# Strided attention over tokens sorted by residue, with a new order of steps and twelve constant matmuls ahead of the first one

## The diff under test

Three things. First, in stage E, XT is written by ScalarE with its tokens sorted by their residue modulo 4, so that every read of keys or values with a step of 4 becomes a contiguous one, one of 8 or 16 becomes a read with a step of 2 or 4, and the attention output is put back in the old order when it is copied out. Second, the four lists of steps are replaced. Third, twelve bf16 matmuls of constants, 128x128 by 128x512 each, stand ahead of TensorE's first step and write a bank that is not yet in use.

```diff
+START_FILLERS = 12
 ORDER_PE = """
-0:xt.A.1 0:h1.A.0.1 0:xt.A.0 0:h2.A.0.1 0:gc.A.0 0:gc.A.1 0:h3.A.0.1 0:gc.A.2 0:h1.A.0.0 0:tf.A.0.1 0:h2.A.0.0
-1:xt.A.0 0:h3.A.0.0 0:tf.A.0.0 0:h1.A.1.1 0:h1.A.1.0 0:h2.A.1.1 1:h1.A.0.0 1:xt.A.1 0:h2.A.1.0 0:h3.A.1.1 0:h3.A.1.0
...
+0:xt.A.1 0:xt.A.0 0:h1.A.0.1 0:gc.A.0 0:h1.A.0.0 0:h2.A.0.1 0:gc.A.1 0:gc.A.2 0:h3.A.0.1 0:h2.A.0.0 0:h3.A.0.0
+0:tf.A.0.1 1:xt.A.1 0:tf.A.0.0 0:h1.A.1.1 0:h1.A.1.0 0:h2.A.1.1 0:h2.A.1.0 0:h3.A.1.1 1:xt.A.0 0:tf.A.1.1 0:h3.A.1.0
...
 ORDER_DVE = """
-0:stats.A.1 0:normal.A.1 1:stats.A.0 0:stats.A.0 0:normal.A.0 0:prepare.A 1:stats.A.1 1:normal.A.0 0:mix.A.0.1
...
+0:stats.A.0 0:stats.A.1 0:normal.A.1 0:prepare.A 0:normal.A.0 1:stats.A.1 1:stats.A.0 1:normal.A.1 1:normal.A.0
...
 def tile_of_keys(columns, stride, t):
+    n = columns.shape[1] // 4
     if stride > 4:
-        return columns[:, ::stride]
-    return columns[:, (0, 2, 1, 3)[t]::4]
+        return columns[:, 0:n:stride // 4]
+    own = (0, 2, 1, 3)[t]
+    return columns[:, n * own:n * own + n]
...
                             elif m == 0:
                                 parts = [(dst.rearrange("p (a b c) -> p a b c", a=2, b=2),
-                                          XT[:, q, f, :].rearrange("p (c b a) -> p a b c", a=2, b=2))]
+                                          XT[:, q, f, :].rearrange("p (b a c) -> p a b c", a=2, b=2))]
                             else:
-                                parts = [(dst[:, at:at + T // step], XT[:, q, f, 0:T:step])
+                                parts = [(dst[:, at:at + T // step], XT[:, q, f, 0:P:step // 4])
                                          for at, step in ((0, 4), (P, 8), (P + 64, 16))]
...
+                ones = ident_twice[:, 0:P].unsqueeze(1).broadcast_to([P, TT, P])
+                for _ in range(START_FILLERS):
+                    pe.matmul(ps[:, SUM_BANK, :].rearrange("p (t k) -> p t k", t=TT), ident_twice[:, 0:P], ones,
+                              start=True, stop=True, skip_group_check=True)
...
                     dst = XT[:, q, :, tokens(h)]
-                    if s in ("B", "D", "E", "F"):
+                    if s == "E":
+                        n = HALF // 4
+                        own = XT[:, q].rearrange("p f (r c) -> p f c r", r=4)[:, :, n * h:n * h + n]
+                        last = act.activation(own, src.rearrange("p f (c r) -> p f c r", r=4), ACT.Copy)
+                    if s in ("B", "D", "F"):
                         last = act.activation(dst, src, ACT.Copy)
...
-                    freed(act.activation(AO[:, q, :], src, ACT.Copy), "sum", s, q, g)
+                    dst = AO[:, q, :]
+                    if s == "E":
+                        dst, src = dst.rearrange("p (c r) -> p c r", r=4), src.rearrange("p (r c) -> p c r", r=4)
+                    freed(act.activation(dst, src, ACT.Copy), "sum", s, q, g)
```

More of the change, by code:

```diff
@@ L48 @@
[L48 to L82, removed]
@@ new lines @@
+1:tf.A.0.0 1:h3.A.0.1 0:kvt.B 0:content.B.0 0:turn.B.0.k 1:tf.A.0.1 0:turn.B.0.q 0:turn.B.1.k 0:turn.B.1.q
+0:content.B.1 0:v.B 1:h1.A.1.1 1:h2.A.1.1 1:h1.A.1.0 0:max.B.0.0 1:h2.A.1.0 1:h3.A.1.1 0:max.B.0.1 1:tf.A.1.1
+1:h3.A.1.0 0:max.B.0.2 1:tf.A.1.0 0:shift.B.0 0:turn.B.2.k 0:exp.B.0.0 0:exp.B.0.1 1:h1.A.2.1 0:turn.B.2.q 0:max.B.1.0
+1:h2.A.2.1 1:h1.A.2.0 0:max.B.1.1 1:h3.A.2.1 1:h2.A.2.0 1:tf.A.2.1 1:h3.A.2.0 0:max.B.1.2 0:sum.B.0.0 0:sum.B.0.1
+0:shift.B.1 1:tf.A.2.0 0:exp.B.0.2 1:back.A.1 0:turn.B.3.k 0:exp.B.1.0 0:sum.B.0.2 1:back.A.0 0:exp.B.1.1 0:turn.B.3.q
@@ new lines @@
+0:max.B.2.0 0:sum.B.1.0 0:exp.B.1.2 1:xt.B.0 0:max.B.2.1 0:sum.B.1.1 0:divide.B.0 0:max.B.2.2 0:sum.B.1.2 0:shift.B.2
+1:xt.B.1 0:divide.B.1 0:exp.B.2.0 1:latent.B 0:sum.B.2.0 0:exp.B.2.1 0:exp.B.2.2 1:kvt.B 0:max.B.3.0 1:turn.B.0.q
+0:sum.B.2.1 0:sum.B.2.2 0:max.B.3.1 0:divide.B.2 1:content.B.0 0:max.B.3.2 1:turn.B.0.k 0:shift.B.3 1:turn.B.1.k 1:v.B
+0:exp.B.3.0 0:exp.B.3.1 0:exp.B.3.2 0:sum.B.3.0 0:sum.B.3.1 1:turn.B.1.q 0:sum.B.3.2 0:divide.B.3 0:att.B.1
+1:max.B.0.0 0:proj.B.1 0:att.B.0 1:max.B.0.1 1:content.B.1 1:max.B.0.2 0:proj.B.0 1:shift.B.0 1:turn.B.2.k 1:exp.B.0.0
@@ new lines @@
+0:xt.C.1 1:turn.B.2.q 1:max.B.1.0 0:xt.C.0 0:h1.C.0.1 1:max.B.1.1 0:h1.C.0.0 0:h2.C.0.1 1:max.B.1.2 0:h2.C.0.0
+0:h3.C.0.0 0:h3.C.0.1 0:gc.C.0 1:shift.B.1 0:gc.C.1 1:exp.B.0.1 0:tf.C.0.1 0:gc.C.2 1:sum.B.0.0 1:exp.B.0.2
+1:sum.B.0.1 1:exp.B.1.0 1:turn.B.3.k 0:h1.C.1.1 1:max.B.2.0 1:sum.B.0.2 0:h2.C.1.1 0:tf.C.0.0 1:max.B.2.1 1:turn.B.3.q
+1:exp.B.1.1 0:h3.C.1.1 1:sum.B.1.0 1:exp.B.1.2 1:divide.B.0 0:h1.C.1.0 1:max.B.2.2 1:sum.B.1.1 0:h2.C.1.0 1:shift.B.2
+1:sum.B.1.2 0:h3.C.1.0 0:tf.C.1.1 0:tf.C.1.0 1:exp.B.2.0 0:h1.C.2.1 1:divide.B.1 0:h1.C.2.0 1:max.B.3.0 0:h2.C.2.1
@@ new lines @@
+1:max.B.3.1 0:h3.C.2.1 0:h2.C.2.0 0:tf.C.2.1 1:max.B.3.2 0:h3.C.2.0 0:tf.C.2.0 1:exp.B.2.1 1:shift.B.3 1:sum.B.2.0
+0:back.C.1 0:back.C.0 1:exp.B.2.2 1:sum.B.2.1 1:exp.B.3.0 1:sum.B.2.2 0:xt.D.1 1:exp.B.3.1 0:xt.D.0 0:inner.D.1
+0:inner.D.0 1:sum.B.3.0 1:exp.B.3.2 1:sum.B.3.1 0:relu.D.1.1 0:relu.D.0.0 1:divide.B.2 1:sum.B.3.2 0:relu.D.0.1
+0:relu.D.0.2 0:relu.D.1.2 1:divide.B.3 0:relu.D.0.3 0:relu.D.1.0 1:att.B.1 0:relu.D.1.3 1:att.B.0 0:mout.D.0
+0:mout.D.1 1:proj.B.0 1:proj.B.1 0:xt.E.0 0:xt.E.1 0:content.E.1 1:xt.C.0 0:content.E.0 1:xt.C.1 1:h1.C.0.0 1:h1.C.0.1
@@ new lines @@
+1:gc.C.0 1:h2.C.0.0 1:h2.C.0.1 1:h3.C.0.0 1:gc.C.1 0:max.E.3.0 1:gc.C.2 1:h3.C.0.1 1:tf.C.0.0 1:tf.C.0.1 0:shift.E.3
+0:max.E.2.0 1:h1.C.1.0 1:h1.C.1.1 1:h2.C.1.0 1:h2.C.1.1 1:h3.C.1.0 1:h3.C.1.1 0:shift.E.2 1:tf.C.1.0 0:exp.E.3.0
+0:part.E.0 0:max.E.1.0 1:tf.C.1.1 0:part.E.1 0:max.E.1.1 0:v.E 1:h1.C.2.1 0:max.E.0.0 0:shift.E.1 1:h2.C.2.1
+1:h1.C.2.0 0:max.E.0.1 1:h3.C.2.1 1:h2.C.2.0 1:tf.C.2.1 0:max.E.0.2 1:h3.C.2.0 1:tf.C.2.0 0:sum.E.3.0 1:relu.D.0.1
+1:back.C.1 0:exp.E.1.0 1:back.C.0 0:divide.E.3 0:exp.E.2.0 0:exp.E.1.1 0:sum.E.2.0 1:xt.D.0 1:xt.D.1 0:max.E.0.3
@@ new lines @@
+1:inner.D.0 1:inner.D.1 1:relu.D.0.3 1:relu.D.1.3 0:shift.E.0 0:exp.E.0.0 0:sum.E.1.0 1:relu.D.1.1 1:relu.D.0.2
+0:divide.E.2 0:sum.E.1.1 1:mout.D.0 1:relu.D.1.2 1:mout.D.1 0:exp.E.0.1 0:sum.E.0.0 0:exp.E.0.2 0:sum.E.0.1
+0:exp.E.0.3 1:xt.E.1 0:divide.E.1 1:xt.E.0 0:sum.E.0.2 1:content.E.1 0:sum.E.0.3 0:divide.E.0 1:part.E.0 0:att.E.0
+0:att.E.1 1:part.E.1 0:proj.E.0 0:proj.E.1 1:content.E.0 1:v.E 1:max.E.3.0 0:xt.E2.0 1:relu.D.1.0 0:xt.E2.1
+1:shift.E.3 1:max.E.2.0 0:up.1.0 1:exp.E.3.0 0:up.0.0 1:shift.E.2 1:sum.E.3.0 1:relu.D.0.0 1:exp.E.2.0 0:up.0.1
@@ new lines @@
+0:up.0.2 1:divide.E.3 1:max.E.1.0 0:up.0.3 1:max.E.1.1 0:up.1.1 1:max.E.0.0 1:shift.E.1 0:down.0 1:max.E.0.1 0:up.1.2
+1:max.E.0.2 0:up.1.3 1:max.E.0.3 0:down.1 1:exp.E.1.0 1:shift.E.0 1:sum.E.2.0 1:exp.E.1.1 1:sum.E.1.0 1:divide.E.2
+1:sum.E.1.1 1:exp.E.0.0 1:exp.E.0.1 1:sum.E.0.0 1:exp.E.0.2 0:xt.F.0 1:sum.E.0.1 0:relu.F.0.2 0:inner.F.0 0:relu.F.1.1
+0:xt.F.1 1:exp.E.0.3 1:divide.E.1 0:relu.F.1.0 0:inner.F.1 1:sum.E.0.2 1:sum.E.0.3 0:relu.F.1.2 1:divide.E.0 1:att.E.1
+0:relu.F.0.3 1:att.E.0 1:proj.E.1 0:relu.F.0.1 0:mout.F.0 1:proj.E.0 1:xt.E2.1 0:relu.F.0.0 1:up.1.0 1:up.1.1
@@ L85 @@
+1:relu.F.0.2 1:xt.E2.0 0:relu.F.1.3 1:up.1.2 1:relu.F.0.1 1:up.1.3 1:up.0.0 1:up.0.1 1:down.1 1:up.0.2 1:up.0.3
+1:down.0 0:mout.F.1 1:relu.F.0.0 1:xt.F.1 1:inner.F.1 1:xt.F.0 1:relu.F.1.2 1:inner.F.0 1:relu.F.1.1 1:relu.F.1.3
+1:relu.F.0.3 1:relu.F.1.0 1:mout.F.0 1:mout.F.1
 """
 ORDER_DVE = """
-0:stats.A.1 0:normal.A.1 1:stats.A.0 0:stats.A.0 0:normal.A.0 0:prepare.A 1:stats.A.1 1:normal.A.0 0:mix.A.0.1
-1:normal.A.1 0:mix.A.0.0 0:mix.A.1.0 0:mix.A.1.1 0:mix.A.2.0 0:mix.A.2.1 0:back.A.0 0:back.A.1 0:stats.B.0 0:stats.B.1
@@ L89 @@
[L89 to L98, removed]
@@ L114 @@
-1:mout.F.1
+0:stats.A.0 0:stats.A.1 0:normal.A.1 0:prepare.A 0:normal.A.0 1:stats.A.1 1:stats.A.0 1:normal.A.1 1:normal.A.0
+0:mix.A.0.1 0:mix.A.0.0 0:mix.A.1.1 0:mix.A.1.0 0:mix.A.2.1 0:mix.A.2.0 0:back.A.0 0:back.A.1 0:stats.B.0 0:stats.B.1
+0:normal.B.1 0:normal.B.0 0:latent.B 0:kvt.B 1:mix.A.0.0 0:content.B.0 0:turn.B.0.k 0:turn.B.0.q 0:turn.B.1.k
+1:mix.A.0.1 0:turn.B.1.q 0:content.B.1 0:max.B.0.0 0:max.B.0.1 0:max.B.0.2 0:shift.B.0 1:mix.A.1.0 1:mix.A.1.1
+0:turn.B.2.k 0:max.B.1.0 0:turn.B.2.q 0:max.B.1.1 0:max.B.1.2 1:mix.A.2.1 0:shift.B.1 1:mix.A.2.0 0:turn.B.3.k
@@ new lines @@
+1:back.A.1 1:back.A.0 1:stats.B.0 1:stats.B.1 0:max.B.2.0 1:normal.B.0 0:turn.B.3.q 0:max.B.2.1 0:divide.B.0
+0:max.B.2.2 1:normal.B.1 0:shift.B.2 0:divide.B.1 1:latent.B 1:kvt.B 0:max.B.3.0 1:turn.B.0.q 0:max.B.3.1 0:divide.B.2
+0:max.B.3.2 1:content.B.0 1:turn.B.0.k 0:shift.B.3 1:turn.B.1.k 1:turn.B.1.q 0:divide.B.3 1:max.B.0.0 0:proj.B.1
+1:max.B.0.1 0:stats.C.1 1:content.B.1 0:normal.C.1 1:max.B.0.2 0:proj.B.0 1:shift.B.0 0:stats.C.0 1:turn.B.2.k
+0:normal.C.0 1:max.B.1.0 1:turn.B.2.q 1:max.B.1.1 1:max.B.1.2 1:shift.B.1 0:mix.C.0.1 1:turn.B.3.k 1:max.B.2.0
@@ new lines @@
+1:max.B.2.1 1:turn.B.3.q 0:mix.C.0.0 1:divide.B.0 1:max.B.2.2 1:shift.B.2 0:mix.C.1.1 0:mix.C.1.0 1:divide.B.1
```

(24 more changed lines are left out.)

88 lines of the change are left out of this document (40 added, 48 removed).

## The program it belongs to

```python
STRIDES = [1, 1, 2, 2, 2, 2, 4, 4, 4, 4, 8, 8, 8, 8, 16, 16]
def hepos_attention(x, Wqkv, bqkv, Wout, bout):
    qkv = x @ Wqkv + bqkv
    q, k, v = jnp.split(qkv, 3, axis=-1)
    ...
    for h, stride in enumerate(STRIDES):
        k_s = k[:, h, ::stride, :]
        v_s = v[:, h, ::stride, :]
        scores = jnp.einsum('bqd,bkd->bqk', q[:, h], k_s) * scale
        attn = jax.nn.softmax(scores, axis=-1)
        outs.append(jnp.einsum('bqk,bkd->bqd', attn, v_s))
    ...
    return out @ Wout + bout
x = x + 0.5 * _L0_ffn_ref(_layernorm(x, axis=-1), ...)     # stage A
x = x + _L0_attn_ref(_layernorm(x, axis=-1), ...)          # stage B
x = x + 0.5 * _L0_ffn_ref(_layernorm(x, axis=-1), ...)     # stage C
x = x + 0.5 * _L1_ffn_ref(_layernorm(x, axis=-1), ...)     # stage D
x = x + _L1_attn_ref(_layernorm(x, axis=-1), ...)          # stages E, E2
x = x + 0.5 * _L1_ffn_ref(_layernorm(x, axis=-1), ...)     # stage F
```

## Where the time went without the edit

| what | value |
| --- | --- |
| time, median of 3 (lowest to highest) | 561.25 us (561.02 to 568.34) |
| the profiled execution: its time, its span | 564.17 us, 562.2 us |
| spans of the cores | 552.6 to 562.2 us |
| granted clock, medians of the two dies | 0.917 and 0.919 |
| TensorE matmul busy | 460.2 us (82%) |
| VectorE busy | 327.5 us (58%) |
| ScalarE busy | 263.0 us (47%) |
| GpSimd busy | 135.8 us (24%) |
| chain that ended last, by engine | PE 58%, DVE 21%, ACT 12%, issue 5% |

### Its profile

The page is one execution under the profiler, slowest core; times in us unless marked ns, Lnnn a source line. Parts: engine busy times, 40 slices in busy tenths (PEclk is TensorE's granted clock), DMA queues, the critical chain, the costliest instruction groups (busy, mean ns, idle before and its releaser), DMA issues.

```text
span 562.2 us, 7630 instructions; the slowest of 8 cores (552.6 to 562.2 us)
## 1 busy us (share of the span) xinstructions
PE 460.2 (82%) x2652; PEld 308.5 (55%) x2652; DVE 327.5 (58%) x712; ACT 263.0 (47%) x483; POOL 135.8 (24%) x147
## 2 busy tenths in 40 slices
PE   3977785999698889988897889886998998779953
...
PEclk9998797999988899998998699988986999779975
...
GB/s 216 132 131 228 100 77 218 232 112 187 96 131 89 203 217 130 188 37 187 2 1 2 28 221 146 1 0 2 17 149 214 17 0 2 0 18 2 1 19 37
DMA packets 32645, 53.29 MB, mean 95 GB/s; under 512 B 5536, under 2 KB 12000, under 8 KB 32512
## 3 DMA queue, kind: packets, MB, share of 16 engines
...
## 4 chain that ended last, share of the span: by engine, by line
PE 58%; DVE 21%; ACT 12%; issue 5%; POOL 2%; DMA 1%; DVEq 0%; POOLq 0%; ACTq 0%
PE ps L604 52%; DVE MX L1061 4%; PE ps L631 3%; PE ps L617 3%; ACT PR L1325 3%; DVE XN L980 2%; DVE stats L972 1%; POOL rstd L1407 1%; ACT other L1350 1%; DVE QK L1071 1%; DMA X<-in_L_attn_x 1%; ACT other L1248 1%; ACT L1325 1%; DVE other L990 1%; DVE MX L1055 1%
## 5 line engine op out<-in xcount | busy, mean ns | idle before, releaser
L604 PE MATMUL ps<-QK 64*128 64x256 f32 (+5 forms) x692 | 87.6, 361 | 23.7 <-ACT PR L1325 10.9
L604 PEld LDWEIGHTS ps<-QK 64*128 64x128 f32 x692 | 55.8, 193 | 61.8 <-issue 27.0
L1407 POOL TENSOR_TENSOR rstd<-var,neg_half 128x2 f32<-128x2 f32 (+1 forms) x34 | 25.2, 742 | 230.2 <-DVE var L965 222.5
L1325 ACT ACTIVATE PR<-ps 128x1024 f32<-128x1024 f32 (+3 forms) x74 | 65.6, 935 | 30.5 <-PE ps L604 29.9
L604 PE MATMUL ps<-XT,first 128*128 128x256 f32 x192 | 54.7, 438 | 13.2 <-DVE XT L991 11.0
L1061 DVE TENSOR_REDUCE MX<-ps 128x2 f32<-128x256 f32 (+2 forms) x64 | 48.9, 817 | 24.0 <-PE ps L604 24.0
L604 PEld LDWEIGHTS ps<-XT,first 128*128 128x128 f32 x192 | 40.8, 220 | 22.8 <-issue 15.0
L604 PE MATMUL ps<-other,first 128*128 128x256 f32 x144 | 43.1, 419 | 4.5 <-ACT other L1254 3.0
L1055 DVE TENSOR_REDUCE MX<-ps 128x2 f32<-128x1024 f32 (+6 forms) x32 | 27.5, 903 | 28.4 <-PE ps L604 26.9
L631 PE MATMUL ps<-ident,XN 128*128 128x128 f32 x112 | 21.0, 327 | 22.8 <-DVE XN L980 22.1
L1452 POOL TENSOR_SCALAR_AFFINE_SELECT PR<-PR 128x512 f32<-128x512 f32 (+1 forms) x24 | 19.8, 825 | 72.5 <-ACT PR L1325 72.5
...
## 6 DMA issues: line engine op xcount, KB each, us to landing
...
```

The costliest lines, as they stand in the source:

```text
L604: return pe.matmul(dst, lhsT, rhs, start=start, stop=stop, skip_group_check=True)
L1325: freed(act.activation(PR[0:m, tile_of((s, q, g, r)), 2 * pair:2 * pair + 2, lo:T], ps[0:m, b:b + 2, 0:T - lo], ACT.Exp, scale=SCALE[s]), ...
L1407: pool.tensor_tensor(rstd[:, q, own], var[:, q, own], neg_half[:, own], ALU.pow).then_inc(rstd_ready.sem, 1)
```

## Timing with the edit

The edit saved 7.6% of the run time.

The changed kernel takes 521.1 us (519.3 to 521.87), and the ratio to the kernel before is 0.924, 95% interval 0.912 to 0.935. By that ratio it is some 43 us less (40 us between the two medians), where 8.5 us were forecast. The profiled execution took 521.87 us, its span is 520.2 us on the slowest core, and the spans of the cores run from 507.0 to 520.2 us.

A forecast was written before the change was run, and what follows sets the result against it. TensorE was taken to bound most of the kernel, its matmuls busy for 82% of the span. Terms 8 - 1 + 2.5 + 1 = 10.5 us, 80% kept as 8.5 us, gave 552.7 us, range 543 to 562 us.

The forecast's parts named there:

- The rest of the new order: Four new lists beyond the start: left without a price; some freed TensorE time expected to turn into waits for VectorE and ScalarE.
- I keep 80%: Whole kernel: of 10.5 us possible gain 80% kept, 8.5 us, for new waits for VectorE and ScalarE.
- The start: Kernel start, VectorE: sequence 0's halves get statistics before sequence 1's, avoiding a 2.88 us DMA wait; counted 2.5 us.
- The fillers: TensorE's start: twelve constant matmuls may bring the fast clock earlier, about 2 us, but could outlast the gap by 1 us.
- Sorted tokens: Stage E, TensorE: contiguous reads save 3.8 us on 512-column products, 3 us on value loads, 1 us on smaller key products.
- The charge of 1 us for scattered copies: ScalarE: scattered writes in four copies and eight sums, with slack there, set against the sorted tokens' gain: 1 us.
- The strongest rival: Stages B and E: new lists put sequence 1's work where it holds up sequence 0; about 568 us, no separate chance given.

## Review

### Why the prediction was wrong

The main cause of the measured 43 us (44.6 us on the median core) is the new order of steps. With the four new lists alone, tokens unsorted and no fillers, the median core took 521.8 us against 557.1 us: 35 us. Sorting the tokens on top of that brought 8.3 us (513.5 us), the twelve constant products 1.0 us (512.5 us). The prediction had 552.7 us, in a range of 543 to 562.

- **"The rest of the new order I can't price; I keep 80%."** This is the step that failed. The prediction gave the lists 2.5 us at the start and nothing behind it, and even cut the sum for new waits. Behind the first product of stage B the new lists took away 36 us. The profile before had the room for it to read: TensorE idle for 103.7 of 557.1 us on the median core, with one wait of 6.49 us for a mix that VectorE reached late, and 11 to 12 us of waits for the exponentials. The new lists won 19.4 us of that idle time, and the other half of their gain is in the next point.
- **Idle time was priced once, and it can cost twice.** With the new lists alone TensorE's idle time fell by 19.4 us, and its busy time by 15.9 us for the same products. The median core's granted clock rose from 0.919 to 0.948, which by an estimate from these two and the spans is 36 us less at half clock, worth some 15 us of busy time. Waits went with the lower clock: behind a wait of 6.49 us eight first-layer products took 3.75 us at a granted clock of 0.50, on all eight cores of the kernel before. In the changed kernel, behind a wait of 1.07 us, they took 1.99 us at 1.00 on seven cores, but 3.67 us at 0.54 on one; with the new lists up to stage E only two cores of eight had 1.99 us behind the same short wait. So one wait does not settle the clock of the products behind it. That the clock follows the waits as a whole is read from these rows; no run changed the clock by itself.
- **The gain is no single wait.** With the new lists only up to sequence 0's first rounds of stage B the long wait was gone, and yet the kernel was but 0.3% faster (ratio 0.997, 0.993 to 1.000): the old order behind it waited instead, 7.2 us in seven waits within 32 us, of which 4.0 us were for ScalarE's exponentials and the rest for VectorE, and TensorE's idle time as a whole did not fall. With the new lists up to stage E the 22 us won by then were kept, and the lists from there on added 12.5 us. So the gain is earned all along. In the one stretch that was compared step by step, it is earned where a step that is ready stands between two steps of one attention chain: 26.1 us for steps that took 32.4 us in the old order.
- **Fewer switches of ScalarE's tables, which the prediction did not look at.** The new lists need 17 table loads, the old ones 21, at 1.28 us each. Two single-column exponentials that brought four loads back, at places in the coupling network, cost 3.7 us on the median core, or 2.4 us between the medians of three executions each. So the loads are a part of the lists' 35 us, a tenth or so if they cost as much elsewhere. The Trainium skill, ScalarE: Activation LUTs, section "What ACT_TABLE_LOAD costs", gives 1283 ns for the load, which this trace shows, and another 1380 ns of drain with every switch. That second part the trace does not show: at one of the added loads the activation before it ended at 115.45 us, the load ran from 115.47 to 116.75 us, and the activation behind it began at 116.77 us. The measurement decides here.
- **The start, 2.5 us for taking sequence 0's halves first: missed.** With only these steps exchanged the first product of stage B came at 66.8 us against 66.4, and the time was 560.4 us against 559.9. The prediction did not ask what the next gate was: GpSimd's copies of the weights start at 52.0 us when the last weights have landed, in the changed kernel at 54.65 us, and the normalization of stage B stands behind them. In the kernel before, on its slowest core, GpSimd waited only 1.40 us for VectorE behind those copies, and no more could be won there. In the changed kernel VectorE was ready for stage B at 54.7 us and stood still for 10.35 us.
- **The fillers, 1 us net: right in size.** On the slowest core they filled 3.74 to 7.92 us and did not delay the first transposes; on the others they ended at up to 9.01 us, and on six of them they did, by 0.2 to 0.8 us. The first eight first-layer products took 1.89 us with them on seven cores of eight, and 2.9 to 3.6 us without. Taken together that is 2.2 us won at 21 us, and 1.0 us at the end, which is hardly clear of the noise.
- **Sorted tokens, 8 us less 1 us: right in size for TensorE, less sure for the kernel.** With sorted tokens alone the stage E products lost 7.2 us. The kernel gained 4.6 us by its ratio (0.992, 0.987 to 0.997), and 7.1 us on a median core that also had a higher clock (0.930 against 0.917); on top of the new lists it was 8.3 us. A product of 512 columns read with a step of four float32 values started every 0.90 us, read without a step every 0.43 us; a load of 128 weights took 329 ns and takes 190 ns. The Trainium skill, Advanced Engine Details and Errata, section "SBUF Cachelines", says that reads are slowed when each goes to another line of 16 bytes; a step of four float32 values is 16 bytes, and these rows agree. The charge of 1 us for scattered copies was right in size, but came from one kind alone: the four copies that write XT sorted take 1.06 us each and not 0.60 us, and TensorE waited 1.8 us for such copies in stage E where it had waited 0.7 us (core 1); the eight of the attention output, which read scattered and write in order, take 0.60 us as before.
- **The strongest rival, worse interleaving and 568 us,** named the right lever with the wrong sign.
